# Earlier logarithm and first ramp, and an output product ahead of the exponent sums, in a state-space layer

## The edit

VectorE takes the last step of the step sizes (the one that waits for the logarithm) after the third of nine multiply-adds of the last convolution tile, and the second block of expert outputs after the fourth; both came behind the tile. ScalarE takes the logarithm ahead of the first SiLU, where it had come behind two SiLUs and six drains, and drains the last projected tile behind the fourth SiLU. GpSimd writes the first copy of the step sizes and the first ramp without waiting for the first transposes; the clearing of the state block follows them. TensorE forms the exponent sums of the second chunk behind the output product of the first. The allocation order of the PSUM banks follows that.

```diff
--- before.py
+++ after.py
@@ -83,11 +83,13 @@
             add(("xt", c), 0, "dve")
             add(("decay", c), 1, "act")
             add(("c4", c), 5, "act")
-            for g in range(G):
+            for g in range(G if c != 1 else 0):
                 add(("d", c, g), (3, 6, 7)[g], "act")
             add(("cb", c), 4, "dve")
         if c > 0:
             add(("y", c - 1), 2, "dve")
+        for g in range(G if c == 1 else 0):
+            add(("d", c, g), (3, 6, 7)[g], "act")
     for c in range(CH):
         add(("yt", c), c % 2, "act")
     for k, (n, g) in enumerate((n, g) for n in range(HALVES) for g in range(G)):
@@ -674,14 +676,15 @@
                             last = v.scalar_tensor_tensor(conv_sum, win, w, conv_sum, ALU.mult, ALU.add)
                         if t < 8:
                             link(last)
+                        if (m, t) == (3, 2):
+                            time_steps(3)
+                        if experts and (m, t) == (3, 3):
+                            add_outputs(it, 1)
                     last.then_inc(S["conv_done"], 1)
-                    if m > 0:
+                    if 0 < m < 3:
                         time_steps(m)
                     if experts and m == 1:
                         add_outputs(it, 0)
-
-                if experts:
-                    add_outputs(it, 1)
 
 
                 dve.wait_ge(S["filled"], full(it, ("xt", 0)))
@@ -923,14 +926,14 @@
                                         compare_op=ALU.is_ge, fill=0.0, base=0, pattern=[[0, NH], [1, P]],
                                         channel_multiplier=-1).then_inc(S["ramp_ready"], 1)
 
-                pool.wait_ge(S["filled"], full(it, ("xt", 0))).then_inc(passed, 1)
-                p.memset(state_bd[:], 0.0).then_inc(S["sbd_ready"], 1)
                 pool.wait_ge(S["da_ready"], at(it, "da_ready", 1)).then_inc(passed, 1)
                 pool.wait_ge(S["da_split"], at(it, "da_split", 1)).then_inc(passed, 1)
                 repeat_da(0)
                 if experts:
                     pool.wait_ge(S["h_used"], prev(it, "h_used", 2 * HT)).then_inc(passed, 1)
                 make_ramp(0)
+                pool.wait_ge(S["filled"], full(it, ("xt", 0))).then_inc(passed, 1)
+                p.memset(state_bd[:], 0.0).then_inc(S["sbd_ready"], 1)
                 repeat_da(1)
                 for c in range(CH - 1):
                     make_ramp(c + 1)
@@ -1053,14 +1056,15 @@
                     gelu(it, u)
                 if experts:
                     gate_row(it, 1)
+                act.wait_ge(S["dt_one"], at(it, "dt_one", 1))
+                s.activation(dt_tmp[:, 3], dt_tmp[:, 2], ACT.Ln).then_inc(S["dt_log"], 1)
                 silu(0)
                 silu(1)
-                for m in range(4, CONV_TILES + G):
-                    projected(m)
-                act.wait_ge(S["dt_one"], at(it, "dt_one", 1))
-                s.activation(dt_tmp[:, 3], dt_tmp[:, 2], ACT.Ln).then_inc(S["dt_log"], 1)
                 silu(2)
+                projected(4)
+                projected(5)
                 silu(3)
+                projected(6)
 
                 out_of(("ends",), w_dt, bank(("ends",))[:, 0:CH * NH].rearrange("p (c h) -> p c h", c=CH), ACT.Exp)
                 for c in range(CH):
@@ -1304,6 +1308,17 @@
                 pe.wait_ge(S["da_ready"], at(it, "da_ready", 1))
                 pe.wait_ge(reader(before(("ends",))), freed(it, ("ends",)))
                 mm(bank(("ends",))[:, 0:CH * NH], strict[:], da_t[:].rearrange("p c h -> p (c h)"), start=True, stop=True).then_inc(S["filled"], 1)
+                def exponent_sums(c):
+
+                    pe.wait_ge(S["ramp_ready"], at(it, "ramp_ready", 2 * (c + 1)))
+                    if experts and c == 0:
+                        pe.wait_ge(S["y_added"], prev(it, "y_added", 2))
+                    for g in range(G):
+                        pe.wait_ge(reader(before(("d", c, g))), freed(it, ("d", c, g)))
+                        for k in range(2):
+                            last = mm(bank(("d", c, g)), strict_r[:], ramp[:, k, g * HPG:(g + 1) * HPG, :], start=k == 0, stop=k == 1)
+                        last.then_inc(S["filled"], 1)
+
                 pe.wait_ge(S["silu_done"], at(it, "silu_done", CONV_TILES))
                 for c in range(CH + 1):
                     if c < CH:
@@ -1325,14 +1340,8 @@
                         mm(bank(("c4", c))[:, 0:P], c_copies[r:r + 2 * D_STATE, :], bc_t[r:r + 2 * D_STATE, cols], start=True, stop=True)
                         nc.tensor.transpose(bank(("c4", c))[:, P:P + D_STATE], bc_t[r:r + D_STATE, cols],
                                             ident[r:r + D_STATE, r:r + D_STATE]).then_inc(S["filled"], 1)
-                        pe.wait_ge(S["ramp_ready"], at(it, "ramp_ready", 2 * (c + 1)))
-                        if experts and c == 0:
-                            pe.wait_ge(S["y_added"], prev(it, "y_added", 2))
-                        for g in range(G):
-                            pe.wait_ge(reader(before(("d", c, g))), freed(it, ("d", c, g)))
-                            for k in range(2):
-                                last = mm(bank(("d", c, g)), strict_r[:], ramp[:, k, g * HPG:(g + 1) * HPG, :], start=k == 0, stop=k == 1)
-                            last.then_inc(S["filled"], 1)
+                        if c != 1:
+                            exponent_sums(c)
                         if c > 0:
                             pe.wait_ge(S["att_ready"], at(it, "att_ready", c * G))
                         pe.wait_ge(reader(("c4", c)), read(it, ("c4", c)))
@@ -1356,6 +1365,8 @@
                                           x_w[:, b % 2].rearrange("p (g r) q -> p g r q", g=G)[:, :, r, :], start=True, stop=True,
                                           skip_group_check=True)
                         last.then_inc(S["filled"], 1)
+                        if c == 1:
+                            exponent_sums(c)
 
                 def piece(ups=(), downs=(), row=None):
```

## The computation

```python
dt = jax.nn.softplus(zxbcdt[..., D_INNER + CONV_DIM:] + dt_bias)
xBC = jax.lax.conv_general_dilated(xBC, kern, (1, 1), 'SAME', feature_group_count=CONV_DIM, ...) + conv_b
xBC = jax.nn.silu(xBC).reshape(B, L, CONV_DIM)      # split into x, Bm, Cm
dA = dtc * A                                        # chunks of 128 tokens, 8 of them
dA_cs = jnp.cumsum(dA, axis=2)
Lmat = jnp.exp(dA_cs[:, :, :, None, :] - dA_cs[:, :, None, :, :])
att = jnp.einsum('bcihn,bcjhn->bcijh', Ch, Bh) * Lmat * dtc[:, :, None, :, :]
att = jnp.where(causal[None, None, :, :, None], att, 0.0)
y_intra = jnp.einsum('bcijh,bcjhp->bcihp', att, xc)
# plus y_inter from the state carried from chunk to chunk
```

## The kernel as it stood

| what | value |
|---|---|
| time, median of 3 | 6768.06 us (6761.22 to 6771.68) |
| profiled execution, its own time | 6768.96 us |
| its span | 6767.2 us |
| mean granted TensorE clock | 0.921 |
| TensorE matmul busy | 5864.0 us (87%) |
| VectorE busy | 4115.9 us (61%) |
| ScalarE busy | 3531.4 us (52%) |
| GpSimd busy | 1580.9 us (23%) |
| ScalarE table loads in the group of line 977 | 181, 1283 ns each |

### One profiled run, no edit

One profiled execution on the slowest core, in us unless ns is written; L12 is line 12 of the kernel. 1 busy time (PEld: TensorE's weight loads), 2 busy tenths in 40 slices (PEclk: granted clock), 3 DMA queues, 4 the chain that ended last, 5 costly groups with the idle time before them and its releaser, 6 DMA issues.

```text
span 6767.2 us, 104381 instructions
## 1 busy us (share of the span) xinstructions
PE 5864.0 (87%) x33488; PEld 4049.7 (60%) x33488; DVE 4115.9 (61%) x8089; ACT 3531.4 (52%) x6226; POOL 1580.9 (23%) x1252
## 2 busy tenths in 40 slices
PE   4788989889898898988889898898988989889899
PEld 3456556665656666566565666655656565666656
DVE  6556575655666656565665756557565566655652
ACT  2335555555555555545555455555555555555554
POOL 1013131221312213131231312213122131321314
PEclk9779989899898998989989899998989989899999
DMA  1000000000000000000000000000000000000000
GB/s 55 5 8 8 9 8 3 11 8 11 6 3 11 8 11 6 3 11 8 11 6 11 4 8 11 8 9 8 3 11 8 11 6 3 11 8 11 6 3 8
DMA packets 24078, 61.24 MB, mean 9 GB/s; under 512 B 5074, under 2 KB 5972, under 8 KB 23508
## 3 DMA queue, kind: packets, MB, share of 16 engines
q1 hardware_dynamic: 23508, 54.02, 2.8%
HBM read 41.42 MB, written 12.58 MB: 8 GB/s over the span
## 4 chain that ended last, share of the span: by engine, by line
PE 61%; DVE 16%; issue 10%; ACT 9%; POOL 1%; DMA 1%; ACTq 0%; SPq 0%; DVEq 0%; POOLq 0%
PE h_ps L1192 10%; PE front_ps L1192 8%; PE front_ps L1459 6%; DVE xs L674 6%; PE front_ps L1267 4%; PE front_ps L1443 4%; PE h_ps L1430 3%; PE front_ps L1472 3%; PE front_ps L1348 3%; PE front_ps L1351 2%; PE front_ps L1389 2%; PE y_ps L1225 2%; PE y_ps L1229 2%; PE y_ps L1230 2%; PE y_ps L1226 2%
## 5 line engine op out<-in xcount | busy, mean ns | idle before, releaser
L898 POOL TENSOR_TENSOR h_lo<-h_raw,h_hi 128x512 fp32r<-128x512 f32 x768 | 1084.7, 1417 | 4160.4 <-ACT h_hi L978 4160.3
L1192 PE MATMUL h_ps<-ffn_in,w 128*128 128x512 f32 x3840 | 1083.7, 416 | 87.6 <-ACT h_hi L978 51.1
L977 ACT ACTIVATE h_raw<-h_ps,b 128x512 f32<-128x512 f32 x768 | 529.3, 689 | 939.0 <-PE y_ps L1230 616.1
L1192 PEld LDWEIGHTS h_ps<-ffn_in,w 128*128 128x128 f32 x3840 | 724.8, 197 | 288.1 <-ACT h_hi L978 79.7
L997 ACT ACTIVATE probs<-front_ps 128x512 f32<-128x512 f32 (+3 forms) x1152 | 506.7, 489 | 566.8 <-PE front_ps L1446 378.1
L785 DVE TENSOR_REDUCE mx<-h_ps 128x1 f32<-128x512 f32 (+1 forms) x960 | 493.5, 553 | 416.8 <-PE h_ps L1430 260.3
L674 DVE SCALAR_TENSOR_TENSOR xs<-x_pad,conv_w,xs 128x1024 f32<-128x1024 f32 (+1 forms) x512 | 724.3, 1415 | 18.2
L978 ACT ACTIVATE h_hi<-h_ps,b 128x512 fp32r<-128x512 f32 x768 | 524.6, 683 | 0.0
L1459 PE MATMUL front_ps<-probs,ones 128*32 128x512 f32 (+3 forms) x2304 | 506.1, 518 | 0.0
L1459 PE MATMUL front_ps<-probs,v_tok 128*32 128x512 f32 (+3 forms) x2304 | 506.0, 518 | 0.0
L1443 PEld LDWEIGHTS front_ps<-q_t,k_t 98*128 98x128 f32 x1152 | 218.6, 198 | 418.1 <-ACT probs L997 251.3
(11 more groups left out here) (245 smaller groups left out, 11516.0 us busy)
## 6 DMA issues: line engine op xcount, KB each, us to landing
x_raw<-x_dram SPq DMA_DIRECT2D x16, 512.0 KB, 4.0
x_raw<-x_dram SPq DMA_DIRECT2D x32, 256.0 KB, 5.1
x_res<-x_dram SPq DMA_DIRECT2D x16, 512.0 KB, 3.9
out_dram<-acc SPq DMA_DIRECT2D x32, 256.0 KB, 2.0
group_mean<-group_mean_dram SPq DMA_DIRECT2D x16, 256.0 KB, 6.3
x_res<-x_dram SPq DMA_DIRECT2D x16, 256.0 KB, 4.6
out_dram<-acc SPq DMA_DIRECT2D x32, 128.0 KB, 2.3
w_raw<-w_dram SPq DMA_DIRECT2D x4, 768.0 KB, 4.7
```

The source lines that it names most:

```text
L898: p.tensor_tensor(h_lo[:, u % 2, :], h_raw[:, u % 2, :], h_hi[:, u % 2, :].bitcast(F32), ALU.subtract).then_inc(S["h_lo_ready"], 1)
L977: s.activation(h_raw[:, u % 2, :], up_ps(u), ACT.Gelu, bias=b1[:, col:col + 1])
L1192: last = mm(dst, l, r, start=start and i == 0, stop=stop and i == 4)
```

## Measured

Run time went down by 0.71%.

The changed kernel takes 6717.41 us (median of 4 runs, 6716.31 to 6721.43) against 6765.82 us (median of 4, 6761.22 to 6771.68): a ratio of 0.9929, 95% interval 0.9912 to 0.9946, or 48 us less. The profiled execution took 6721.43 us, its span is 6719.6 us, and the mean granted clock rose from 0.921 to 0.928. ScalarE's instructions fell from 6226 to 6210, one table load for each of the 16 images.

The account below looks back on a forecast made before the run. A chain across engines, not one busy engine, was taken to set the time. Fifteen images times 1.1 us (16 us), plus some 6 to 15 us in the mean for the clock, led to 6746 us, range 6708 to 6765 us.

Parts of the forecast that it names:

- Where the last convolution tile ends: VectorE's last convolution tile: 3.8 us of moved work plus 0.4 us of waiting for the logarithm, ending at about 2998.9.
- The waits on GpSimd: First chunk on TensorE: waits of 1.17 and 0.52 us for GpSimd's copy and ramp vanish; sums start about 2.9 us earlier.
- The clock: First chunk on TensorE: if the clock stays high, another 2 to 3 us per image, weighed at a third.
- The give-back by the new order: Second chunk's sums follow the first output product, delaying the next ramp; third chunk's sums start only 1.1 us earlier.
- The sum: Whole loop: fifteen images times 1.1 us is 16 us, first image gains little, clock adds some 6 to 15 us.
- The other side: Last convolution tile: GpSimd's ramp slows VectorE by some 2 us, transposes start later, 6783 us; chance of slower 0.12.

## Review

### Why the prediction was right on the direction and too small in size

**Main cause, shown.** The time fell by 48 us because the first chunk's exponent sums no longer wait for the logarithm, for GpSimd's copy of the step sizes and for the masked ramp that GpSimd writes, and because TensorE runs that chunk at its full clock. With the earlier logarithm and ramp and the old order of TensorE the kernel took 6669.7 us against 6769.7 us beside it, 100 us less. With the ramp then put back to its late place it took 6724.5 us, which is 55 us more. In the changed kernel itself the late ramp made 6786.7 us in its single run. The other half of the change, the first output product ahead of the second chunk's sums, lost 48 us of the 100 (6717.4 us), and made in the kernel before by itself it cost 63 us (6833.0 us).

**Where the last convolution tile ends: right in size, one term for another.** The prediction put 3.8 us of other work and 0.4 us of waiting for the logarithm into the tile and had it end 4.3 us later in the image than before. Counted from the start of the image's third convolution tile it ended at 26.97 us, before at 22.85 us, which is 4.1 us later. But the last step of the step sizes did not wait for the logarithm. In place of that wait one multiply-add beside GpSimd's ramp took 0.43 us more than alone. That the two sizes are the same is luck. The transposes started 1.4 us earlier in the image, forecast 1.2 us, and were done 1.8 us earlier, as they took 0.55 us at the full clock and 0.90 us before.

**The waits on GpSimd: right.** Both waits in the first chunk, 1.17 and 0.52 us, are gone. The first sums started at 30.3 us from the start of the third tile, before at 34.9 us: 4.6 us earlier, forecast 2.9 us. What is over came from the transposes, decays, copies and transposed columns, which ran at the full clock, and from 0.2 us at the start of the transposes.

**The clock: weighed too low, and the step that made the size wrong.** The prediction gave a third of a chance to the clock staying high and 2 to 3 us an image to it. For 15 images that is 30 to 45 us, and a third of it 10 to 15 us; the prediction wrote 6 to 15 us and took 6, so that its own numbers asked for a forecast 4 to 9 us lower. The full clock came in all 14 images of the loop, 0.97 against 0.51 around the transposes. The windows of the kernel before and after show it (us, busy time and instructions of PE, PEld, DVE, ACT, POOL, then granted clock, DMA share, GB/s):

```profile
2996.00:2999.00 3.00, 0.06 (x1) 0.00 (x0) 0.46 (x2) 2.86 (x4) 0.00 (x0) 0.85 0.00 0
2999.00:3003.00 4.00, 1.63 (x5) 1.00 (x5) 3.24 (x9) 3.88 (x5) 0.45 (x2) 0.50 0.02 6
3003.00:3007.00 4.00, 2.92 (x10) 2.38 (x11) 2.03 (x4) 0.80 (x2) 3.89 (x4) 0.50 0.00 0
3007.00:3011.00 4.00, 4.00 (x12) 2.74 (x12) 0.61 (x3) 1.79 (x3) 1.25 (x1) 0.50 0.00 0
```

```profile
2971.00:2976.00 5.00, 4.99 (x15) 4.02 (x16) 3.95 (x5) 2.40 (x5) 0.40 (x1) 0.66 0.00 0
2976.00:2980.00 4.00, 3.97 (x22) 2.79 (x20) 1.60 (x5) 3.83 (x8) 0.92 (x2) 1.00 0.00 0
2980.00:2984.00 4.00, 3.26 (x27) 2.50 (x26) 3.62 (x8) 1.56 (x4) 3.50 (x3) 1.00 0.00 0
```

Before, TensorE was busy for 0.06 us from 2996 to 2999 and came to the transposes at 0.50, which is 1.2 GHz; it then ran at 1.2 GHz for the whole first chunk. After, ScalarE takes three SiLUs ahead of the drains, so the last 15 projection matmuls fall right ahead of the transposes. The clock did fall behind an idle gap of 2.15 us ahead of these matmuls (0.66 over them), but it was back at 1.00 for the transposes and the first chunk, which is 2.4 GHz. Its size is measured in the kernel with the early logarithm and ramp and the old order: with 16 of these projection matmuls left out in each image (its outputs are then not those of the layer) the clock around the transposes was 0.54, the first state update came 2.3 us later, and the time was 6721.3 us, 52 us more. The Trainium skill, TensorE: Matmul & The Clock Gate, section "HAM oscillation — how this bites in real kernels", says that gaps in TensorE's work pull the clock down in the middle of a kernel; these windows agree: 0.50 at the transposes right behind the idle stretch, 1.00 where 5 us of matmuls stand between the gap and the transposes.

**The clock gave nothing as long as the ramp was late.** With 17 extra matmuls ahead of the transposes and nothing else changed, the kernel before took 6774.3 us, ratio 1.0006 (0.9996 to 1.0015). The transposes ran at the full clock, but the wait for the ramp grew from 0.52 to 1.60 us and the clock fell in it. Where a later wait decides, a faster stretch ahead of it mostly lengthens that wait. With the early logarithm and the old order, the early ramp at the low clock took 6721.3 us, the late ramp with the clock partly up (0.81) 6724.5 us, and the early ramp at the full clock 6669.7 us. So of the 100 us, 46 and 43 us were left without the one or the other. No run has the early logarithm with both the late ramp and the low clock, so its worth without either stays open.

**The give-back by the new order: right in kind.** The prediction said that the ramp behind the second chunk's sums would be held back by the first output product and take most of the gain. After, the first state update came 7.0 us earlier and the second 3.4 us earlier; the third chunk's sums waited 1.77 us for their ramp, which they had not done before. They started 3.15 us earlier than before (44.25 against 47.40 us behind the start of the third tile), forecast 1.1 us. The 2 us between the two are near the 2.3 us measured for the clock, but that is in part luck, since the forecast had no term for a second fall of the clock, in the first output product, which came in 13 of the 14 images. The order cost 2.4 us an image in the chunk loop, by the kernel with the old order (first update 39.93, last 79.60, against 38.75 and 82.02 us). In the one image in which that second fall did not come, the second update was 1.0 us later than with the old order, in the other 13 it was 2.5 us later; so by this one image some 1.5 us of the cost go with the clock and 1 us with the late ramp. The order cost 0.7 us more an image behind the loop, which is not explained.

**The sum.** In an image of the loop the last state update comes 3.45 us earlier and the next image 3.55 us earlier; 14 times 3.55 are 50 us, the first image gives 1.7 us and the last takes 3.4 us back, which makes 48 us. The last image loses because the clock fell behind its wait for the third ramp and stayed at 0.50 for 10.2 us. The prediction had 15 times 1.1 us and a mean of 6 us for the clock.

**The other side came, but small.** It had been feared that GpSimd's ramp would slow the convolution beside it by some 2 us. These are single multiply-adds of the last tile after the change, and GpSimd's instructions of the same time:

```profile
2964.57 1.67 DVE L676 SCALAR_TENSOR_TENSOR xs<-x_pad,conv_w,xs 128x512 f32<-128x512 f32 x1
2970.76 1.18 DVE L676 SCALAR_TENSOR_TENSOR xs<-x_pad,conv_w,xs 128x512 f32<-128x512 f32 x1
2971.98 0.75 DVE L676 SCALAR_TENSOR_TENSOR xs<-x_pad,conv_w,xs 128x512 f32<-128x512 f32 x1
2963.92 1.77 POOL L901 TENSOR_TENSOR h_lo<-h_raw,h_hi 128x512 fp32r<-128x512 f32 x1 [1.19 <-ACT h_hi L981]
2967.53 0.86 POOL L917 COPY x<-da_t 128x384 f32<-128x384 f32 x1 [1.84 <-DVE da_lo L660]
2969.85 1.54 POOL L925 TENSOR_SCALAR_AFFINE_SELECT ramp<-da_lo 128x1536 fp32r<-128x1536 f32 x1
```

With GpSimd idle a multiply-add takes 0.75 us. The one that starts beside the second half of the ramp takes 1.18 us, and the one beside GpSimd's tensor_tensor takes 1.67 us (1.66 us before the change too). GpSimd's copy takes 0.86 us beside a multiply-add and 0.50 us before the change. The cost stayed at 0.43 us because most of the ramp ran beside the expert outputs, which read one input from PSUM (where TensorE writes) and one from SBUF (the engines' common memory); they took 1.42 and 1.28 us a pair, as before. With the ramp late the last tile ended 0.41 us earlier in the image, but the transposes were done only 0.04 us earlier. The Trainium skill, GPSIMD Engine Reference, section "1. Specifications", says that the two engines share their way to SBUF and contend when VectorE runs a two-port mode or reads two inputs from SBUF. The multiply-adds read two, and the trace agrees: 1.18 against 0.75 us.

### What to carry to other kernels

Where several engines hand a small chain to each other, ask of each reordering when the single buffers come free: an output product moved ahead of the sums that release the only ramp buffer came 1.2 us earlier itself and made the next one 2.4 us later, in part by the late ramp and in part by a fall of the clock. Put independent matmuls right ahead of a short stretch in which engines wait for each other, so that it starts at the full clock, and remove its waits too: with a wait left in it the higher clock gave nothing here (6774.3 against 6769.7 us). Look at single instructions and not at a group's mean before calling two engines undisturbed. When a change has two halves, time each alone: this one was 100 us of gain and 48 us of loss.

### What the runs showed of the hardware

The clock also fell in a stretch in which TensorE was busy most of the time. In the changed kernel, between the B and C product of the second chunk and the end of the first output product:

```profile
2981.00:2984.50 3.50, 2.76 (x23) 1.93 (x22) 3.45 (x7) 0.80 (x2) 2.76 (x3) 1.00 0.00 0
2984.50:2988.00 3.50, 3.50 (x31) 2.33 (x30) 1.03 (x5) 0.00 (x0) 0.00 (x0) 0.52 0.00 0
2988.00:2991.50 3.50, 2.60 (x17) 2.02 (x15) 3.06 (x7) 3.30 (x9) 2.32 (x2) 1.00 0.00 0
```

TensorE was busy 2.76 of 3.50 us with many small matmuls (23 of them, one wait of 0.74 us) and then got 0.52 of the clock for 3.5 us, before it rose again. With the old order the exponent sums, wide matmuls, stand ahead of that product, and the granted clock of the ninth image is 1.00 from the transposes to the end of the loop. The fall came in 13 of the loop's 14 images; there the first output product took some 3.4 us and the sums behind it 2.2 to 2.3 us, where they take 2.6 and 1.7 us at the full clock. In the kernel before with the new order alone the same product ran at the full clock in 12 of the 14 images, so the small matmuls alone do not explain the fall, and its reason stays open.

A switch of ScalarE's table costs 1.28 us and nothing that shows behind it:

```profile
2964.35 1.28 ACT L1060 ACT_TABLE_LOAD   x1
2965.64 0.29 ACT L1060 ACTIVATE x<-x 128x96 f32<-128x96 f32 x1
2965.95 1.28 ACT L1035 ACT_TABLE_LOAD   x1
2967.24 3.23 ACT L1035 ACTIVATE xs<-xs,conv_b 128x1024 f32<-128x1024 f32 x3
```

The Trainium skill, ScalarE: Activation LUTs, section "What ACT_TABLE_LOAD costs", gives about 1283 ns for the load and a drain on top, some 2.66 us in all for a switch. The load agrees. ScalarE's instruction ahead of the first load ended 0.02 us before it, the logarithm starts 1.29 us behind the start of its load and the SiLU 1.29 us behind the start of its own, so for this chain 1.3 us a switch is what counts, and the measurement decides.
